# An expert layer that gathers its tokens through a table of slots, in place of a scatter of all tokens

## The edit

The row numbers of all tokens are split into a group of 128 slots (high part) and a place in it (low part). For each of the 98 tiles of 128 tokens, VectorE makes a one-hot matrix of the low part and one of the high part that carries the token number; ScalarE makes one of the high part that carries the probability, as relu(p - p * |column - high|); TensorE multiplies them and adds into one PSUM bank. The result is a table with token and probability of every slot. The buffer xe, its zeroing, the scatter stage (the function scatter) and the appended columns are gone. In the expert stage GpSimd copies a block's token numbers from the table and gathers its rows from xf with two indirect transfers; the same numbers, passed on by two further copies, address x2 and the output later. The weights of the first two experts are loaded by SyncE in the routing stage, and those of the others by SyncE too. The weight tiles are allocated before routing.

```diff
-        act.dma_start(m.xe[bass.ds(t * (ZERO * P), ZERO * P), :].rearrange("(p n) f -> p n f", p=P),
-                      m.zeros[:, 0:XW].rearrange("p (o f) -> p o f", o=1).to_broadcast([P, ZERO, XW])
-                      ).then_inc(m.xe_zeroed, 16)
...
+def load_expert(sp, m, e, u):
+
+    one = slice(e, e + 1) if isinstance(e, int) else bass.ds(e, 1)
+    sp.dma_start(m.w1[u][:, :, :], m.w_e1[one].rearrange("o (k p) f -> p (o k) f", p=P)).then_inc(m.weights_loaded[u], 16)
+    sp.dma_start(m.w2[u][:, :, :], m.w_e2[one].rearrange("o (k p) f -> p (o k) f", p=P)).then_inc(m.weights_loaded[u], 16)
+    sp.dma_start(m.b1[u][:, :], m.in_b_e1[:, one, :].rearrange("p o f -> p (o f)")).then_inc(m.weights_loaded[u], 16)
+    sp.dma_start(m.b2[u][:, :], m.in_b_e2[one, :].to_broadcast([P, D])).then_inc(m.weights_loaded[u], 16)
...
+            @block.sync
+            def _(sp):
+                for u in range(2):
+                    load_expert(sp, m, u, u)
...
+                def distance(j):
+                    nc.scalar.activation(away[:, j % HOT, :], place[:, :], ACT.Abs, bias=hi[:, j:j + 1], scale=-1.0
+                                         ).then_inc(away_ready, 1)
+
+                act.wait_ge(rows_ready, 1)
+                distance(0)
+                for j in range(UNITS):
+                    if j + 1 < UNITS:
+                        distance(j + 1)
+                    if j >= HOT:
+                        act.wait_ge(slots_added, j + 1 - HOT)
+                    wait_apart(act, away_ready, j + 1, m.act_passed)
+                    nc.scalar.activation(hi_hot[:, j % HOT, 1, :], away[:, j % HOT, :], ACT.Relu,
+                                         bias=top[:, j:j + 1], scale=minus_top[:, j:j + 1]).then_inc(prob_hot, 1)
...
+                for j in range(UNITS):
+                    pe.wait_ge(token_hot, j + 1)
+                    wait_apart(pe, prob_hot, j + 1, m.pe_passed)
+                    nc.tensor.matmul(slot_ps[:, :, :], lo_hot[:, j % HOT, :], hi_hot[:, j % HOT, :, :], start=(j == 0),
+                                     stop=(j == UNITS - 1)).then_inc(slots_added, 1)
...
-                nc.vector.tensor_tensor(m.row[:, :], row[:, :], spare_f[:, :], ALU.add)
-
-                nc.vector.tensor_scalar(m.token[:, :], spare_f[:, :], float(1 - TRASH), None, ALU.add)
+                link(nc.vector.tensor_tensor(row[:, :], row[:, :], spare_f[:, :], ALU.add))
+                nc.vector.tensor_scalar(token[:, :], spare_f[:, :], float(1 - TRASH), None, ALU.add)
+                nc.vector.tensor_scalar(minus_top[:, :], top[:, :], -1.0, None, ALU.mult)
+                link(nc.vector.tensor_copy(row_i[:, :], row[:, :]))
+                link(nc.vector.tensor_scalar(hi_i[:, :], row_i[:, :], LOG_P, None, ALU.arith_shift_right))
+                nc.vector.tensor_copy(hi[:, :], hi_i[:, :]).then_inc(rows_ready, 1)
+                dve.wait_ge(rows_ready, 1)
+                link(nc.vector.scalar_tensor_tensor(lo[:, :], hi[:, :], float(-P), row[:, :], ALU.mult, ALU.add))
+
+                for j in range(UNITS):
+                    if j >= HOT:
+                        dve.wait_ge(slots_added, j + 1 - HOT)
+                    nc.vector.tensor_scalar(lo_hot[:, j % HOT, :], place[:, :], lo[:, j:j + 1], None, ALU.is_equal)
+                    nc.vector.tensor_scalar(hi_hot[:, j % HOT, 0, :], place[:, :], hi[:, j:j + 1], token[:, j:j + 1],
+                                            ALU.is_equal, ALU.mult).then_inc(token_hot, 1)
...
+                dve.wait_ge(slots_added, UNITS)
+                link(nc.vector.scalar_tensor_tensor(empty[:, :], slot_ps[:, 0, :], 0.0, spare_row[:, :],
+                                                    ALU.is_equal, ALU.mult))
+                link(nc.vector.scalar_tensor_tensor(slot_f[:, :], slot_ps[:, 0, :], -1.0, empty[:, :],
+                                                    ALU.add, ALU.add))
+                nc.vector.tensor_copy(m.slot_i[:, :], slot_f[:, :])
+                link(nc.vector.tensor_copy(m.slot_prob[:, :], slot_ps[:, 1, :]))
...
+        def slots_of(of, e, n, first):
+            at = (e * (ROWS // P) + (n - first) * TT).with_bounds(min_val=0, max_val=GROUPS - TT)
+            return of[:, bass.ds(at, TT)]
...
-                def load(e, u):
-                    one = bass.ds(e, 1)
-                    pool.dma_start(w1[u][:, :, :], m.w_e1[one].rearrange("o (k p) f -> p (o k) f", p=P)
-                                   ).then_inc(weights_loaded[u], 16)
-                    pool.dma_start(w2[u][:, :, :], m.w_e2[one].rearrange("o (k p) f -> p (o k) f", p=P)
-                                   ).then_inc(weights_loaded[u], 16)
-                    pool.dma_start(b1[u][:, :], m.in_b_e1[:, one, :].rearrange("p o f -> p (o f)")
-                                   ).then_inc(weights_loaded[u], 16)
-                    pool.dma_start(b2[u][:, :], m.in_b_e2[one, :].to_broadcast([P, D])
-                                   ).then_inc(weights_loaded[u], 16)
+                def pass_on(n):
+
+                    nc.gpsimd.tensor_copy(target_i[:, :], next_i[:, :]).then_inc(indices, 1)
+                    wait_apart(pool, indices, 3 * n + 1, m.pool_passed)
+                    nc.gpsimd.tensor_copy(next_i[:, :], fetch_i[:, :]).then_inc(indices, 1)
+                    wait_apart(pool, indices, 3 * n + 2, m.pool_passed)
+
+                def fetch():
+                    for tt in range(TT):
+                        nc.gpsimd.indirect_dma_start(
+                            out=tokens[:, tt, :], out_offset=None, in_=m.xf,
+                            in_offset=bass.IndirectOffsetOnAxis(ap=fetch_i[:, tt:tt + 1], axis=0)
+                        ).then_inc(tokens_loaded, 16)
 
                 def move(n):
...
+                def block_of(e, u, ii, n, first):
+                    wait_apart(pool, turned, n + 1, m.pool_passed)
+                    pass_on(n)
+                    nc.gpsimd.tensor_copy(fetch_i[:, :], slots_of(m.slot_i, e, n, first)).then_inc(indices, 1)
+                    wait_apart(pool, indices, 3 * n + 3, m.pool_passed)
+                    fetch()
+                    move(n)
+
...
+                first, end = bounds(pool, NE - 1)
+                wait_apart(pool, turned, end + 1, m.pool_passed)
+                pass_on(end)
+                nc.gpsimd.tensor_copy(fetch_i[:, :], m.spare_i[:, 0:TT]).then_inc(indices, 1)
+                wait_apart(pool, indices, 3 * end + 3, m.pool_passed)
+                fetch()
                 move(end)
+                pass_on(end + 1)
+                move(end + 1)
 
...
-                def load(e, u, ii, n, first):
-
-                    sp.wait_ge(turned, n + 1)
-                    wait_apart(sp, ids_taken, n + 1, m.sp_passed)
-                    sp.dma_start(tokens[:, :, :], rows_of(m.xe, e, n, first)).then_inc(tokens_loaded, 16)
-
-                each(sp, load)
-
-                first, end = bounds(sp, NE - 1)
-                sp.wait_ge(turned, end + 1)
-                sp.wait_ge(ids_taken, end + 1)
-                sp.dma_start(tokens[:, :, :], m.xe[0:TB, :].rearrange("(j p) f -> p j f", p=P)
-                             ).then_inc(tokens_loaded, 16)
-
-                wait_apart(sp, out_free, end + 2, m.sp_passed)
+                with sp.Fori(0, NE // 2 - 1) as ii:
+                    for u in range(2):
+                        first, end = bounds(sp, 2 * ii + u)
+
+                        wait_apart(sp, y_scaled, (end + 1) * TT, m.sp_passed)
+                        load_expert(sp, m, 2 * ii + (2 + u), u)
 
             @block.tensor
             def _(pe):
                 def turn(n):
...
+                    wait_apart(dve, out_free, n + 1, m.passed)
                     wait_apart(dve, y_scaled, (n + 1) * TT, m.passed)
...
-                    dve.wait_ge(x2_gathered, 16 * TT * (n + 1))
+                    dve.wait_ge(x2_gathered, 16 * TT * (n + 2))
...
-                    wait_apart(dve, tokens_loaded, 16 * n + 16, m.passed)
 
                     wait_apart(dve, y_scaled, (n + 1) * TT, m.passed)
-
-                    nc.vector.scalar_tensor_tensor(none[:, :], tokens[:, :, D], 0.0, spare_f[:, :],
-                                                   ALU.is_equal, ALU.mult).then_inc(ids_step, 1)
-                    nc.vector.tensor_copy(prob[:, :], tokens[:, :, D + 1])
-                    dve.wait_ge(ids_step, n + 1)
-                    nc.vector.scalar_tensor_tensor(target[:, :], tokens[:, :, D], -1.0, none[:, :],
-                                                   ALU.add, ALU.add).then_inc(ids_taken, 1)
+                    nc.vector.tensor_copy(prob[:, :], slots_of(m.slot_prob, e, n, first)).then_inc(prob_ready, 1)
...
-                    wait_apart(dve, out_free, n + 2, m.passed)
-                    wait_apart(dve, ids_taken, n + 2, m.passed)
-                    nc.vector.tensor_copy(target_i[:, :], target[:, :]).then_inc(target_ready, 1)
```

(134 more changed lines are left out.)

1 line of the change is left out of this document (removed).

## The computation

```python
# x: 12500 nodes x 256; graph of 212500 edges (src, dst sorted)
xn = layernorm(x)
x = x + gnn(xn) + mix(xn)          # two graph layers (gather rows, weight, sum per node) and linear attention + MLP
h = layernorm(x)                   # what the experts get; the kernel keeps it in DRAM as xf

# ffn: E = 8 experts, each token to one of them, capacity C = ceil(1.25 * T / E)
logits = h @ gate_w + gate_b
probs = softmax(logits)
idx = argmax(probs); prb = probs[idx]
one_hot = one_hot(idx, E)
pos = (cumsum(one_hot, axis=0) * one_hot).sum(-1) - 1      # place of the token in its expert
kept = pos < C
buf = zeros((E, C, D)).at[idx, where(kept, pos, C)].set(h, mode='drop')
hmid = relu(einsum('ecd,edf->ecf', buf, w1) + b1)           # D = 256, F = 1024
ybuf = einsum('ecf,efd->ecd', hmid, w2) + b2
y = nan_to_num(ybuf[idx, minimum(pos, C - 1)] * (prb * kept))
out = x + y
```

## Baseline

| | us |
|---|---|
| time, median of 3 (5253.39 to 5262.02) | 5257.86 |
| the profiled execution's own time | 5257.51 |
| its span | 5255.6 |
| last routing instruction (VectorE) ends | 4477.66 |
| GpSimd scatters, first to last, start of each | 4482.42 to 4606.15 |
| first transpose of tokens for the experts | 4628.07 |
| GpSimd busy / TensorE busy / VectorE busy, whole span | 3445.0 / 4074.3 / 2650.4 |
| stretch 4424 to 4640: TensorE / VectorE / ScalarE / GpSimd busy | 26.73 / 56.85 / 9.57 / 103.65 |
| stretch 4640 to 5256: the same | 563.97 / 276.92 / 94.19 / 173.68 |

### One profiled run, no edit

One profiled execution on the slowest core, in us unless ns is written; L12 is line 12 of the kernel. 1 busy time (PEld: TensorE's weight loads), 2 busy tenths in 40 slices (PEclk: granted clock), 3 DMA queues, 4 the chain that ended last, 5 costly groups with the idle time before them and its releaser, 6 DMA issues. The chain is left out here.

```text
span 5255.6 us, 89454 instructions
## 1 busy us (share of the span) xinstructions
PE 4074.3 (78%) x25266; PEld 3747.3 (71%) x25267; DVE 2650.4 (50%) x9578; ACT 814.5 (15%) x2507; POOL 3445.0 (66%) x3639
## 2 busy tenths in 40 slices
PE   0577777777777777769988999898989987069998
PEld 0467666666667776758888888888888886058886
DVE  7433333333333333355676666767666666234444
ACT  2001111111111111111222222222222222011111
POOL 0577777777777777757777777777777774632222
PEclk9867777777777777778999999999999998589999
DMA  7444444444444444434555454555545553632221
GB/s 212 142 128 132 130 132 132 130 132 130 132 131 133 132 130 132 129 89 125 147 147 152 143 151 145 147 149 146 151 144 148 147 146 109 188 112 70 67 70 65
DMA packets 409075, 693.81 MB, mean 132 GB/s; under 512 B 108237, under 2 KB 275661, under 8 KB 408893
## 3 DMA queue, kind: packets, MB, share of 16 engines
q0 software_dynamic: 177312, 488.43, 32.8%
q1 hardware_dynamic: 195765, 163.17, 10.6%
q10 hardware_dynamic: 35920, 41.25, 2.2%
HBM read 562.84 MB, written 129.68 MB: 132 GB/s over the span
## 5 line engine op out<-in xcount | busy, mean ns | idle before, releaser
L395 PEld LDWEIGHTS sums<-sel,rows 128*128 128x128 f32 x13312 | 1888.7, 222 | 768.0 <-DMA rows<-xn,idx 440.8
L395 PE MATMUL sums<-sel,rows 128*128 128x64 f32 x13312 | 1894.5, 305 | 672.9 <-DMA rows<-xn,idx 354.6
L451 POOL DMA_INDIRECT rows<-xn,idx x1664 | 1577.8, 948 | 642.4 <-issue 630.8
L451 POOL DMA_INDIRECT rows<-h,idx x1664 | 1585.3, 953 | 578.5 <-issue 528.9
L403 DVE TENSOR_SCALAR sel<-cols,rel_now,wgt_now 128x64 f32<-128x64 f32 x3360 | 780.4, 336 | 7.8
L409 DVE TENSOR_TENSOR agg<-agg,sums 128x128 f32 x832 | 240.3, 289 | 783.9 <-issue 604.7
L603 DVE TENSOR_TENSOR pre<-z,b_g 128x256 f32<-128x256 f32 x98 | 41.6, 424 | 526.8 <-PE z L598 526.8
L1807 PE MATMUL y_ps<-w,e_hidden 128*128 128x256 f32 x1248 | 286.1, 389 | 0.0
L1795 PE MATMUL e_hidden_ps<-tokens_t,w 128*128 128x256 f32 x1248 | 279.2, 381 | 4.4 <-DVE e_hidden L1864 3.6
L983 PE MATMUL hidden_ps<-xt,w 128*128 128x128 f32 x1664 | 265.2, 282 | 17.2 <-ACT msg_t L1104 17.0
L1735 POOL DMA_INDIRECT out<-y_result,target_i x80 | 79.5, 994 | 291.3 <-DVE y_result L1849 271.3
(11 more groups left out here) (211 smaller groups left out, 4547.4 us busy)
## 6 DMA issues: line engine op xcount, KB each, us to landing
xe<-zeros ACTq DMA_DIRECT2D x104, 258.0 KB, 4.1
rows<-xn,idx POOLq DMA_INDIRECT x1664
rows<-h,idx POOLq DMA_INDIRECT x1664
w<-in_ffn_w POOLq DMA_DIRECT2D x16, 1024.0 KB
tile<-xn SPq DMA_DIRECT2D x105, 128.0 KB
ln_rows<-in_x SPq DMA_DIRECT2D x52, 256.0 KB
xn<-ln_normed ACTq DMA_DIRECT2D x52, 256.0 KB, 4.4
kv_tile<-xn SPq DMA_DIRECT2D x104, 128.0 KB
```

Source lines behind the costliest of these rows:

```text
L395: last = nc.tensor.matmul(sums[:, g, h, :], rows[:, u, k, h * P:(h + 1) * P], sel[:, u, k, :], start=(c == 0), stop=(c == GROUP - 1))
L451: nc.gpsimd.indirect_dma_start(out=rows[:, u, k, :], out_offset=None, in_=source, in_offset=bass.IndirectOffsetOnAxis(ap=idx[:, u, k:k + 1 ...
```

## Expected

It took ScalarE to pace most table steps and TensorE to bound the expert blocks. Terms: 57 us from the stage, plus 5 from the zero stores, less 20 in the experts, 42 us less: 5215 us, range 5170 to 5250.

## Measured

The edit saved 1.1% of the run time.

| | before | after |
|---|---|---|
| time, median, us | 5256.7 (5253.39 to 5262.02) | 5196.9 (5191.6 to 5200.88) |
| span of the profiled execution, us | 5255.6 | 5199.2 |

The ratio is 0.9885, with a 95% interval of 0.9873 to 0.9896. The kernel is 60 us faster: 1.15%.

A forecast was written before the change was run, and what follows sets the result against it.

The forecast's parts named there:

- The stretch: Stage between routing and the first token block: claimed to cost 93 us instead of 150, 57 us gained.
- the step: Table loop before the experts: 98 steps at 0.78 us on average, 76 us in all, most at ScalarE's pace.
- slow start: First steps of the table loop: expected at TensorE's slow pace, low clock, 0.95 us per product.
- What stands around the loop: Conversions, barrier, GpSimd's index copies and first fetch around the table loop: about 17 us.
- Leaving out the zero stores: Under the first gather: dropping the stores frees bandwidth, but GpSimd issues a gather every 1.25 us regardless; counted 5 us gained.
- The expert stage: 39 expert blocks: block estimated at 14.8 us instead of 14.25, about 20 us lost.
- the waits for tokens at the loads of weights: Expert stage, at a change of expert: waits for tokens while weights load were claimed to stay.
- The strongest way to slower: TensorE stays at low clock (93 us for the steps), expert block 16 us from late fetches: 5281 us; slower given 0.10.

## Looking back

### Why the prediction was right, and where two of its terms were not

**The main cause.** The time fell by 59.8 us, where 42 were predicted. The kernel before scattered all tokens to their slots with 98 indirect transfers, which GpSimd issued one each 1.27 us, some 125 us in which TensorE stood. The change builds a table of slots in 98 steps of 0.675 us, 66.2 us in all, and the expert stage gathers by it. The stretch from the first operation of routing to the first transpose of tokens fell from 177.7 to 107.2 us. That is the gain. Loading the first weights early is no large part of it: with the weights loaded late the stretch grows by 4.6 us, and early weights in the kernel before gave a ratio of 0.9999 (0.9989 to 1.0008). The 39 expert blocks gave 21 us back, and 6.8 us of the profiled gain lie outside these two, 2.5 us ahead of routing and 4.3 us behind the last transposes; nothing here shows them to be the change's. The median fell from 5256.7 to 5196.9 us.

**The stretch was predicted 57 us shorter and became 70.6 us shorter.** The term that was mis-sized is the step: I took 0.78 us on average, ScalarE's 0.7 with a slow start at TensorE's low clock. It was 0.675 us, 66 us instead of 76. ScalarE set the pace, as argued: it was busy 59.13 of 60 us, and with its activations left out the step was 0.453 us. The slow start cost 0.1 us at most. TensorE was granted 0.56 of full speed in the first 6 us, mostly its 1.2 GHz level, behind a wait of 11.5 us, and 1.00, the 2.4 GHz level, in the 60 us after that. While it was slow ScalarE went on at 0.68 us a step, into the four buffers, but for one step of 0.78, and TensorE caught up. What stands around the loop, the conversions, the barrier and the first fetch, was put at 17 us and came to 13.7 (107.2 - 27.3 of old routing - 66.2).

**Leaving out the zero stores was counted as 5 us, and no gain shows.** The reason that I gave against it, a gather issued by GpSimd every 1.25 us regardless, was enough by itself. With the stores put back the kernel took 5196.77 us, against 5196.9. The 2.5 us that the profile shows before routing are within the spread of profiles: routing started at 4447.8 to 4455.1 us in four kernels without the stores, and at 4449.0 to 4451.3 us in three with them.

**The expert stage was predicted 20 us longer and was 21.0 us longer, but not by the sum that I made.** I had the blocks at 14.8 us, 20 us over 39 of them, and the waits for tokens at the loads of weights unchanged. In the profiles, leaving out the first block and the 11 blocks at loads of weights and right behind them, the other 27 blocks went from 14.32 to 15.79 us on average, about 40 us more. The 11 blocks went from 204.0 to 184.4 us, 20 us less. The two errors cancelled, and that the total came out at 21 is luck.

The step that failed in the first is the time of the fetch in the block. I saw that GpSimd's order puts the fetch behind the landed scatter, but took a fetch that *starts* near 6 us as just in time. Rows are wanted at 7 us; the fetch starts 4.3 us into the block, takes 2.3 us to issue and 1.8 us to land, so they come at 8.4 us. The fetch's own 4.1 us from start to landing had no place in the sum. The lag doesn't grow from block to block: a scatter starts 12.4 to 12.6 us after the start of the first product of the block before, waits or not, so behind a block that waited 1.3 us the next fetch starts at 3.0 us and its rows are in time, and plain blocks went in turns of 15.7 and 14.5 us. Where GpSimd lost more time the wait was longer: at a change of expert it took 3.3 us and not 2.0 from the scatter to the first copy, and twice it paused for 2.2 us between two transfers. Five of the 27 blocks waited 2.6 to 3.5 us, and two of them had a slowed product; that takes the average to 15.79. With the fetch issued ahead of the wait for the scatter the 27 blocks went back to 14.30 us on average, the 39 blocks from 622.0 to 577.1 us, and the kernel to 5156.4 us. So the order cost about 40 us, two thirds of what the change brought.

In the second error, the waits at the loads of weights, the traces show the smaller wait but not which part of the change made it. In the 11 blocks the waits for tokens fell from 28.9 to 16.6 us, and the slowed products behind them (see the last section) cost 7.8 us where they cost 10.3. Before, GpSimd issued the weights 2 to 3 us into a block, the plain load of tokens followed about 2 us later, and the transposes waited six times, 4.8 us on average. Now SyncE issues the weights 1.4 us into the block and the longest wait for the gathered rows is 3.5 us; with the fetch ahead as well, five waits took 15.2 us and the sixth load caused none. Earlier weights, another queue for the tokens and GpSimd freed of the issue are all changed at once. That was not separated and stays open. Loading only the first two experts' weights early, in the kernel before, did not make these waits shorter (4.7 to 5.6 us). The Trainium skill, DMA: Bandwidth & Descriptors, section "SWDGE vs HWDGE vs iDMA", says that transfers generated by GpSimd and those of the other engines feed different internal queues of a DMA engine, which serves them in turn. Before, weights came by GpSimd and tokens by SyncE; now it is the other way round, and no run here shows what that is worth by itself.

The strongest way to slower that the prediction gave, 5281 us, had TensorE at its low clock for the whole loop and all blocks at 16 us. The second half nearly came true for the 27 blocks, at 15.79 us; the first did not, and the loop was ScalarE's anyway.

### What to carry to other kernels

A scatter or gather that one engine issues tile by tile costs its issue time per tile, here 1.27 us. If the destination index is known for all tiles, inverting the permutation by accumulated one-hot products cost half of that here (0.675 us), on three engines that stood idle.

When a transfer moves to an engine that already works through a chain of waits, write down at what time of the period it is issued and when it lands, not only whether the engine has time left. GpSimd had room in the block, but the fetch stood behind a wait of 2 us that it didn't need, and it cost 40 us; issue what the pacing engine wants first, then wait.

A predicted loss that comes out right in total can hide two wrong terms; cut the stage into its kinds of block before believing the sum.

### What the runs showed of the hardware that was not expected

The graph layers of four kernels with the same code for them ended at 4447.8 to 4455.1 us, a spread of 7 us. A difference of a few us in the whole time can't be told from that; the stretches of the trace can.

A slow TensorE at the start of a loop that another engine paces cost 0.1 us at most: granted 0.56 for 6 us, it made up the lag out of four buffers once it had 1.00.

A wait of TensorE can cost more than itself. In the expert stage of the changed kernel the granted clock fell to 0.50, the 1.2 GHz level, eight times, each time about the end of a wait of 2.6 to 3.5 us, and the product that followed took 8.1 to 8.8 us in place of 7.07, some 11 us in all. Two more such waits (3.0 and 2.5 us) had no slow product behind them, and neither had two of the five at loads of weights with the fetch ahead; none followed the waits of 1.9 us and less. Here is one, by TensorE's rows:

```profile
4858.80 1.11 PE L1793 MATMUL e_turn_ps<-ident,tokens 128*128 128x128 f32 x4 [3.54 <-DMA tokens<-xf,fetch_i]
4859.71 8.30 PE L1816 MATMUL y_ps<-w,e_hidden 128*128 128x256 f32 x32
```
